# Standardising tiles 3 and 4 on VectorE and turning both ahead of the first product, in a two-layer graph network kernel

## The edit

Tile 3 is standardised by VectorE instead of ScalarE at both ends, so that GpSimd makes a shift for tiles 0 to 2 only. TensorE turns tiles 3 and 4 one after the other, ahead of both halves of the first product; the spare matmuls around them are placed and counted otherwise, and in the expert layer they write another bank. In the expert layer VectorE makes the projection's low part after the turned tiles' low parts; of the five bias additions one stands between the two standardisings, one behind the copies of the rows, and three in the stage of the heads.

```diff
--- before.py
+++ after.py
@@ -183,15 +183,16 @@
     nc.vector.tensor_single_scalar(w.mv[:, t, 1:2], w.mv[:, t, 1:2], eps, ALU.add).then_inc(done, 1)
 
 
-def tile_deviations(nc, own, w, var_ready, done):
-
-    for t in range(T - 1):
+def tile_deviations(nc, own, w, var_ready, done, shifts=T - 1):
+
+    for t in range(T):
         own.eng.wait_ge(var_ready, t + 1)
-        own.add(nc.gpsimd.tensor_tensor(w.rstd[:, t:t + 1], w.mv[:, t, 1:2], w.minus_half[:, t:t + 1], ALU.pow))
-        own.settle()
-        nc.gpsimd.tensor_scalar(w.shift[:, t:t + 1], w.mv[:, t, 0:1], w.rstd[:, t:t + 1], -1.0, ALU.mult, ALU.mult).then_inc(done, 1)
-    own.eng.wait_ge(var_ready, T)
-    nc.gpsimd.tensor_tensor(w.rstd[:, T - 1:T], w.mv[:, T - 1, 1:2], w.minus_half[:, T - 1:T], ALU.pow).then_inc(done, 1)
+        ins = nc.gpsimd.tensor_tensor(w.rstd[:, t:t + 1], w.mv[:, t, 1:2], w.minus_half[:, t:t + 1], ALU.pow)
+        if t < shifts:
+            own.add(ins)
+            own.settle()
+            ins = nc.gpsimd.tensor_scalar(w.shift[:, t:t + 1], w.mv[:, t, 0:1], w.rstd[:, t:t + 1], -1.0, ALU.mult, ALU.mult)
+        ins.then_inc(done, 1)
 
 
 def last_standardize(dve, nc, own, w, src, dst, rstd_ready, done):
@@ -1053,6 +1054,12 @@
         sp.dma_start(b1[:], inp[pre + "router_b1"].rearrange("(p a) -> p a", a=1)).then_inc(g.gate_in[layer], 16)
 
 
+def add_output(dve, nc, g, t):
+
+    dve.wait_ge(g.entries[1].xn, t + 1)
+    nc.vector.tensor_tensor(g.att[:, t], g.xn[:, t], g.bo[:], ALU.add).then_inc(g.out_free, 1)
+
+
 def spare_matmuls(nc, g, bank, n):
 
     for _ in range(n):
@@ -1163,7 +1170,7 @@
                 for m in (WV, WO, WK, WQ):
                     pool_eng.wait_ge(g.head_w_hi[m], 1)
                     rest(nc.gpsimd, head_wgt[m], g.head_raw[m]).then_inc(g.head_w_lo[m], 1)
-                tile_deviations(nc, own, g, tile_var, tile_rstd)
+                tile_deviations(nc, own, g, tile_var, tile_rstd, EARLY)
 
         @block.vector
         def _(dve):
@@ -1319,25 +1326,24 @@
                 for t in range(T):
                     add_last(t)
             else:
-                dve.wait_ge(g.proj_hi, 1)
-                nc.vector.tensor_tensor(projT[1], aux[:].rearrange("p (k m) -> p k m", k=KB), projT[0].bitcast(F32), ALU.subtract).then_inc(g.proj_lo, 1)
                 for t in range(T):
                     add_last(t)
                     last_variance(t)
+                dve.wait_ge(after.xn, EARLY)
+                tile_standardize(nc, own, g, g.x1, g.xn, EARLY, tile_rstd, after.xn)
                 dve.wait_ge(g.bias_in, 48)
-                dve.wait_ge(after.xn, EARLY)
-                for t in range(EARLY):
-                    nc.vector.tensor_tensor(g.att[:, t], g.xn[:, t], g.bo[:], ALU.add).then_inc(g.out_free, 1)
-                last_standardize(dve, nc, own, g, g.x1, g.xn, tile_rstd, after.xn)
+                add_output(dve, nc, g, 0)
+                tile_standardize(nc, own, g, g.x1, g.xn, T - 1, tile_rstd, after.xn)
                 split_early_low(dve, nc, g, after)
                 for t in range(EARLY, T):
                     split_late_low(dve, nc, g, after, t)
+                dve.wait_ge(g.proj_hi, 1)
+                nc.vector.tensor_tensor(projT[1], aux[:].rearrange("p (k m) -> p k m", k=KB), projT[0].bitcast(F32), ALU.subtract).then_inc(g.proj_lo, 1)
                 own.add(nc.vector.tensor_copy(g.xn_parts[0][:], g.xn[:]))
                 own.settle()
                 own.add(rest(nc.vector, g.xn_parts, g.xn))
                 own.settle()
-                for t in range(EARLY, T):
-                    nc.vector.tensor_tensor(g.att[:, t], g.xn[:, t], g.bo[:], ALU.add).then_inc(g.out_free, 1)
+                add_output(dve, nc, g, 1)
 
         @block.scalar
         def _(act):
@@ -1397,7 +1403,6 @@
                 for t in range(1, EARLY):
                     standard(t)
                 split_early_high(act, nc, g, after)
-                standard(EARLY)
                 for t in range(EARLY, T):
                     split_late_high(act, nc, g, after, t)
 
@@ -1506,19 +1511,17 @@
                         at = HB_AT + (i * KB + k) * H
                         mm = nc.tensor.transpose(fm[0][:, 1, at:at + H], g.hb[:, i, k * P:(k + 1) * P], g.ident[0:H, 0:H])
                 mm.then_inc(g.hb_mm, 1)
-                pe.wait_ge(g.proj_lo, 1)
-                spare_matmuls(nc, g, aux, 5)
+                spare_matmuls(nc, g, fm[1][:, 0], 8)
                 pe.wait_ge(g.hb_ready, 1)
                 turn_early(pe, nc, g, after)
-                spare_matmuls(nc, g, aux, 4)
+                spare_matmuls(nc, g, fm[1][:, 0], 1)
                 pe.wait_ge(rt_free, (E + 1) * BANKS + T)
                 turn_late(pe, nc, g, after, T - 2)
-                for f in range(KB):
-                    first_product(pe, nc, g, after, 0, f)
+                spare_matmuls(nc, g, fm[1][:, 0], 2)
                 turn_late(pe, nc, g, after, T - 1)
-                spare_matmuls(nc, g, aux, 2)
-                for f in range(KB):
-                    first_product(pe, nc, g, after, 1, f)
+                for half in range(2):
+                    for f in range(KB):
+                        first_product(pe, nc, g, after, half, f)
 
         g.free = [(rt_free, (E + 1) * BANKS + T)]
 
@@ -1634,6 +1637,8 @@
             own.add(nc.vector.memset(g.xn_parts[0][:, :, 0:1].bitcast(F32), 1.0))
             own.add(nc.vector.memset(g.xn_parts[1][:, :, 0:1].bitcast(F32), 0.0))
             own.settle()
+            for t in range(2, T):
+                add_output(dve, nc, g, t)
             key_bias(0)
             first_qk_low(1, 0)
             first_qk_low(1, 1)
@@ -1905,6 +1910,7 @@
             for f in range(KB):
                 project(0, f, WQ)
             pe.wait_ge(consts, 7)
+            pe.wait_ge(g.proj_lo, 1)
             with pe.Fori(0, H - 1) as h:
                 head(h)
             head(H - 1, last=True)
@@ -2089,7 +2095,9 @@
                 nc.vector.tensor_tensor(g.x1[:, t], g.x1[:, t], rt[v % 3][0:R, 0:D], ALU.add).then_inc(row_added, 1)
                 dve.wait_ge(row_added, v + 1)
                 tile_variance(nc, own, g, g.x1, t, 1e-5, tile_var)
-            last_standardize(dve, nc, own, g, g.x1, g.xn, tile_rstd, entry.xn)
+            dve.wait_ge(entry.xn, EARLY)
+            for t in range(EARLY, T):
+                tile_standardize(nc, own, g, g.x1, g.xn, t, tile_rstd, entry.xn)
             split_early_low(dve, nc, g, entry)
             for t in range(EARLY, T):
                 split_late_low(dve, nc, g, entry, t)
@@ -2151,11 +2159,10 @@
             for t in range(EARLY):
                 standard(t)
             split_early_high(act, nc, g, entry)
-            standard(EARLY)
-            split_late_high(act, nc, g, entry, EARLY)
+            for t in range(EARLY, T):
+                split_late_high(act, nc, g, entry, t)
             act.wait_ge(row_lo, 2 * T + HB)
             whole_early(act, nc, g, entry)
-            split_late_high(act, nc, g, entry, T - 1)
             for t in range(EARLY, T):
                 whole_late(act, nc, g, entry, t)
 
@@ -2289,14 +2296,13 @@
             for u in (H3 + HB - 2, H3 + HB - 1):
                 pe.wait_ge(fm_free[u % 2], u // 2 + 1)
             turn_early(pe, nc, g, entry)
-            spare_matmuls(nc, g, aux, 4)
+            spare_matmuls(nc, g, aux, 1)
             turn_late(pe, nc, g, entry, T - 2)
-            for f in range(KB):
-                first_product(pe, nc, g, entry, 0, f)
+            spare_matmuls(nc, g, aux, 2)
             turn_late(pe, nc, g, entry, T - 1)
-            spare_matmuls(nc, g, aux, 2)
-            for f in range(KB):
-                first_product(pe, nc, g, entry, 1, f)
+            for half in range(2):
+                for f in range(KB):
+                    first_product(pe, nc, g, entry, half, f)
 
         g.free = [(tile_var, T)]
 
```

## The computation

```python
# x: 625 nodes x 256; 20000 edges src -> dst
xn = layernorm(x)
x = x + L0_gnn(xn, src, dst) + L0_mix(xn)
x = x + L0_ffn(layernorm(x))              # 8 experts, softmax gates
xn = layernorm(x)
x = x + L1_gnn(xn, edges) + L1_mix(xn)    # graph convolutions; kernel attention, 8 heads
x = x + L1_ffn(layernorm(x))              # 6 experts, the best two of each row

def layernorm(x, eps=1e-5):
    m, v = mean(x, -1), var(x, -1)
    return (x - m) / sqrt(v + eps)

def L1_mix(x):                            # the parts that stand behind the first of the two ends
    q, k = (x @ Wq + bq) * scale, (x @ Wk + bk) * scale
    phi = lambda a: exp(a @ proj.T - 0.5 * sum(a * a)) / sqrt(256) + 1e-6
    ...
    attn_out = attn @ Wo + bo
    out1 = layernorm(x + attn_out)
```

## Where the time went without the edit

| | before |
|---|---|
| median of 3 runs | 678.16 us |
| the profiled execution's own time | 678.88 us |
| its span | 677.1 us |
| PE (TensorE matmul) busy | 657.6 us, 97% |
| DVE (VectorE) busy | 501.6 us, 74% |
| ACT (ScalarE) busy | 389.2 us, 57% |
| POOL (GpSimd) busy | 111.6 us, 16% |
| granted clock from 268 to 275 us | 0.81 |
| granted clock from 275 to 300 and from 586 to 610 us | 1.00 |
| one standardising, on ACT (L206) and on DVE (L212) | 0.60 and 0.41 us |
| three bias additions in a row (L1330) | 1.09 us |
| two bias additions in a row (L1340) | 0.76 us |
| the projection's low part (L1323), at 268.32 us | 0.68 us |

### Profiler output for the unedited kernel

One profiled execution on the slowest core, in us unless ns is written; L12 is line 12 of the kernel. 1 busy time (PEld: TensorE's weight loads), 2 busy tenths in 40 slices (PEclk: granted clock), 3 DMA queues, 4 the chain that ended last, 5 costly groups with the idle time before them and its releaser, 6 DMA issues.

```text
span 677.1 us, 12839 instructions
## 1 busy us (share of the span) xinstructions
PE 657.6 (97%) x4754; PEld 634.3 (94%) x4754; DVE 501.6 (74%) x1048; ACT 389.2 (57%) x662; POOL 111.6 (16%) x130
## 2 busy tenths in 40 slices
PE   8999999999999999899999999999999999999996
PEld 8999999899899998899999999999989789988996
DVE  7899999998566555788888888787746523748563
ACT  7867776998465655556647546555313242365551
POOL 1004022003153354200000000000003042123320
PEclk9999999999899998999999999999999999999998
DMA  4100002000352200211111111110027000042101
GB/s 134 29 1 1 2 1 75 1 1 1 95 191 76 61 18 1 71 32 42 51 46 39 54 46 39 45 42 30 1 68 218 10 9 1 0 129 61 45 1 39
DMA packets 32268, 30.66 MB, mean 45 GB/s; under 512 B 5058, under 2 KB 30329, under 8 KB 32228
## 3 DMA queue, kind: packets, MB, share of 16 engines
q1 hardware_dynamic: 32227, 30.13, 14.5%
HBM read 29.47 MB, written 0.65 MB: 44 GB/s over the span
## 4 chain that ended last, share of the span: by engine, by line
PE 46%; DVE 10%; issue 9%; POOL 4%; ACT 3%; DMA 1%; DVEq 0%; POOLq 0%; ACTq 0%
PE g_fm L139 16%; PE g_rt L139 11%; PE g_fm L1423 5%; PE g_rt L2204 4%; PE g_rt L1438 3%; PE g_fm L2179 3%; DVE heads_phi_k_lo L1672 2%; POOL ffn_w_lo L118 2%; POOL g_w_lo L118 2%; PE g_aux L1846 1%; DVE heads_q_sum L1611 1%; DVE heads_q_half L1614 1%; DVE heads_phi_k_hi L1670 1%; DVE heads_qT_lo L118 1%; DMA ffn_raw<-in_L_ffn_W 1%
## 5 line engine op out<-in xcount | busy, mean ns | idle before, releaser
L779 PE MATMUL g_fm<-count_src_space,count_dst_space 125*125 125x313 bf16 x640 | 108.4, 298 | 0.2 <-DVE count_src_space L488 0.2
L118 DVE TENSOR_TENSOR ffn_hid_lo<-ffn_hid,ffn_hid_hi 128x628 fp32r<-128x628 f32 x56 | 51.1, 915 | 55.6 <-ACT ffn_hid L1351 55.6
L779 PEld LDWEIGHTS g_fm<-count_src_space,count_dst_space 125*125 125x125 bf16 x640 | 86.3, 137 | 1.6 <-DVE count_src_space L488 0.8
L485 DVE TENSOR_SCALAR count_dst_space<-count_node_no,count_dst_f 125x626 bf16<-125x626 f16 x160 | 54.5, 378 | 0.1
L779 PE MATMUL g_rt<-count_src_space,count_dst_space 125*125 125x313 bf16 x160 | 47.7, 298 | 0.0
L1351 ACT ACTIVATE ffn_hid_hi<-g_fm,g_affine 128x628 fp32r<-128x628 f32 x32 | 28.0, 875 | 30.5 <-PE g_fm L1423 26.8
L664 ACT ACTIVATE count_src_space<-count_away,count_field,count_neg_field 125x314 bf16<-125x314 f16 x70 | 39.2, 638 | 0.0
L1989 POOL MEMSET g_edges<- 128x6 f32 x1 | 0.1, 105 | 225.6 <-DVE layer_att L1723 225.6
L118 POOL TENSOR_TENSOR ffn_w_lo<-ffn_raw,ffn_w_hi 128x512 fp32r<-128x512 f32 x19 | 26.4, 1392 | 51.9 <-DVE ffn_w_hi L1180 51.9
L656 ACT ACTIVATE count_away<-count_node_no,count_neg_column 125x314 f16<-125x314 f16 x70 | 32.9, 550 | 0.3
L488 DVE TENSOR_SCALAR count_src_space<-count_node_no,count_column,count_field 125x314 bf16<-125x314 f16 x90 | 32.3, 359 | 0.0
(11 more groups left out here) (451 smaller groups left out, 1914.1 us busy)
## 6 DMA issues: line engine op xcount, KB each, us to landing
first_w<-in_L_ffn_expert_w SPq DMA_DIRECT2D x9, 256.0 KB, 4.7
ffn_raw<-in_L_ffn_expert_w SPq DMA_DIRECT2D x9, 256.0 KB, 2.7
first_w<-in_L_ffn_W SPq DMA_DIRECT2D x8, 256.0 KB, 3.2
ffn_raw<-in_L_ffn_W SPq DMA_DIRECT2D x8, 256.0 KB, 3.7
first_head_raw<-in_L_mix_Wk SPq DMA_DIRECT2D x8, 256.0 KB, 2.7
first_head_raw<-in_L_mix_Wq SPq DMA_DIRECT2D x8, 256.0 KB, 2.8
first_head_raw<-in_L_mix_Wv SPq DMA_DIRECT2D x8, 256.0 KB
first_head_raw<-in_L_mix_Wo SPq DMA_DIRECT2D x8, 256.0 KB, 2.6
```

The source lines that it names most:

```text
L118: return engine.tensor_tensor(lo[at], whole[at], hi[at].bitcast(F32), ALU.subtract)
L485: ins = nc.vector.tensor_scalar(hot_dst[:, i, :], node_no[:], dst_f[:, c:c + 1], None, ALU.is_equal)
L779: mm = nc.tensor.matmul(cnt[t][0:R, 0:LO], hot_dst[:, i, t * R:(t + 1) * R], hot_src[:, i, 0:LO], start=first, stop=last)
```

## A guess before measuring

Chains across the engines at both ends were taken to bound TensorE's start, with later stages mostly TensorE's. Convolution 1.85 plus expert layer 1.25 made 3.1 us, less 0.2 for additions in the heads: 675.3 us, range 674.3 to 676.9.

## Timing with the edit

The kernel now needs 0.57% less time.

The kernel after takes 674.47 us, median of 7 runs (672.91 to 676.39), against 678.16 us before (677.38 to 678.61, 7 runs). The ratio is 0.9943, with a 95% interval of 0.9930 to 0.9956: 3.7 us by the medians, 3.9 by the ratio. The profiled execution took 676.05 us with a span of 673.3 us.

The account below looks back on a forecast made before the run.

Parts of the forecast that it names:

- The mechanism: At both ends, chains across the engines set TensorE's start; a shorter tail should shift everything behind it, 3.1 us less 0.2.
- the convolution's term: Convolution's end: low part 0.83 us earlier plus 1.04 us for turning tile 4 in the copies' wait, together 1.85 us.
- the expert layer's term: Expert layer's end: 0.35 us from an earlier low part plus 0.88 us for the turning between the halves, taken as 1.25.
- moving the projection's low part gives nothing: Expert layer: its 0.68 us on VectorE filled a wait for TensorE, so removing it there gains nothing.
- the 0.2 us held back: Heads: three more bias additions (1.1 us) end just before TensorE's key sums are ready, losing at most some 0.2 us.
- 0.83 forecast: Convolution's end: with both late tiles on VectorE, its low part and TensorE's low pass start 0.83 us earlier.
- 1.04 forecast for the turning between the halves: Convolution's end: turning tile 4 after the first half cost 1.04 us, which now falls into the wait for ScalarE's copies.
- 0.35 to 0.4: Expert layer's end: low part starts at 277.05 instead of 277.46, 0.4 us earlier, of which 0.35 was counted.
- The 0.1 us held back for the eight spare matmuls: Expert layer's end: the eight spare matmuls end where the turning starts, or 0.1 us later.
- 0.88 was forecast for the turning between the halves: Expert layer's end: the turning between the halves goes away, gaining 0.88 us.
- a fall of TensorE's clock through the row of turnings: Both first products: 24 matmul pairs lose about 0.15 us each (3.6), additions delay VectorE's chain 1.7: 680.4 us; slower: 0.04.

## Looking back

### Why the forecast direction held and the gain was larger than forecast

**Main cause.** TensorE comes to the second half of the first product earlier at both ends, because VectorE standardises tiles 3 and 4 while ScalarE copies the early tiles, and tile 4 is turned in that wait and not between the halves. From the last deviation to the next stage's first copy it takes 4.47 us instead of 6.12 at the expert layer and 4.71 instead of 6.64 at the convolution: 1.65 + 1.93 = 3.58 us of the measured 3.7 (ratio 0.9943, 0.9930 to 0.9956). With the convolution's end changed alone, only its span moved (6.64 to 4.72); with the expert layer's end alone, only the other (6.12 to 4.46). The forecast was 678.2 - 2.9 = 675.3 us in a range of 674.3 to 676.9. 674.47 was measured, and the ratio, 678.16 x 0.9943 = 674.29 us, puts it at the range's low edge: the gain was sized 0.8 to 1.0 us too small. The mechanism and the convolution's term were right. The steps that failed are the size of the expert layer's term (1.25 us forecast, 1.65 measured) and the claim that moving the projection's low part gives nothing (0.37 us at the full clock); the 0.2 us held back was mostly not lost either. With these the chains give 1.59 + 1.93 = 3.5 us in the profiled pair, and 3.9 where the experts' last sums run at the full clock.

**The convolution's end, forecast at 1.85 us.** Right: the profile has 1.93. VectorE's early low part, and with it TensorE's pass over it, starts 0.82 us earlier (0.83 forecast; 594.66 against 595.93, less the 0.45 us by which this end came earlier anyway). From that pass's start to the next stage's first copy it takes 1.11 us less (3.49 before, 2.38 after; 1.04 forecast for the turning between the halves), and with the turning put back between the halves 1.12 us returned.

**The expert layer's end, forecast at 1.25 us.** Here the sum was too small: 1.65 us were measured in the profile, and 2.01 us between two executions with the full clock. Three terms were off. First, the early low part came forward by 0.67 us and not by 0.35 to 0.4: tile 4's standardising began 0.04 us after the deviation ended, where 0.16 had been allowed, and the low part followed its start by 0.33 us where 0.46 had been allowed. The 0.1 us held back for the eight spare matmuls ahead of the turning was not needed in this profile, and with five of them the end takes 4.47 us as well. But they are not always free: in the profiled execution with the turning put back between the halves, TensorE came late from slow sums, the eight stood ahead of the turning, and the low part began 0.61 us later. Second, from the low part's pass to the first copy it took 0.98 us less (3.36 before, 2.38 after), where 0.88 was forecast for the turning between the halves, read from matmul to matmul (280.66 - 279.78). Third is the next point.

**"Moving the projection's low part gives nothing."** This step failed. It was read from one profile, in which the clock was at its lower level during the experts' last sums, so that TensorE was late and the 0.68 us on VectorE fell into a wait for it. That wait is 0.81 us with the low part moved, and 0.21 us of it were left with the low part in place. With the full clock and the low part in its old place VectorE's first addition began 1.39 us after the last sums, and with it moved 1.01 us; the last deviation came after 7.93 and 7.56 us. The move is worth 0.37 us in such executions and nothing in the profiled pair. The 7.93 rest on one execution, the 7.56 on four.

**The 0.2 us held back for the three bias additions in the heads.** Mostly not needed: 1.65 us of lead at the heads' first key copy are 1.59 at the convolution's last sums. Of the five additions the placing of two mattered: with three between the standardisings the span was 4.94 us instead of 4.47.

**The rival, a fall of TensorE's clock through the row of turnings, with the additions holding up the heads (680.4 us).** It did not come: the granted clock is 1.00 from 272 to 286 and from 586 to 602 us in the profile after, and the lead of 1.65 us was not lost in the heads. Its price was too low, too: near 182 us, where the clock was 0.50, two pairs of matmuls over 314 columns started every 1.05 us instead of every 0.58, so that a pair lost 0.23 us and not 0.15. The clock acts elsewhere, and by chance: in the profiled pair a longer stretch at 1.2 GHz near 180 us cost the kernel after 1.58 us (0.40 us early ahead of it, 1.18 late behind it), and one that fell on the program's last sums cost the kernel before 1.5 us.

**What stays open.** Over 71 runs, fitted at equal clock, the change is worth 4.0 us of time and 4.4 us of the core's span, each give or take 0.4. The time outside the span is 1.7 us in every run before and 1.7 to 2.9 us after, and no run shows why. The two ends alone, 2.1 and 2.3 us of time by the same fit, are known to 0.4 and 0.6 us. So whether the last tenths beyond the 3.9 us of the chains are real stays open.

### What to carry to other kernels

Where one engine makes the last rows ready, and another has copies to do first, give the rows to the engine that is free and turn them in the wait that is there anyway; what stands between two halves of a product costs nearly its full length: 1.00 and 1.15 us from weight load to weight load here, and 0.98 and 1.11 us were won. Before a small operation is called hidden, see at which clock the profile caught the engine that hides it: the 0.81 us of waiting that hid the projection's low part at 1.2 GHz were some 0.3 us at 2.4 (an estimate: 0.68 us of work less the 0.37 us that it cost). And compare kernels by spans between two marks in the trace as well as by their times, when chance stretches of lower clock are as large as the gain.

### What the runs showed of the hardware

- The granted clock falls to 0.5 for some stretches in single executions of one program (near 183, 269 and 668 us in the profile before), and where they fall differs from execution to execution: the mean of a run is 0.988 to 0.999. What TensorE did before differs as well: it had been idle for 1.26 us up to 178.96 us, ahead of the first stretch, and is shown busy for all of the 4 us from 662 to 666 us, ahead of the last. Each 0.001 went with 0.38 us, and the stretch on the program's last sums alone was worth 1.5 us.
- With the convolution's end changed alone the kernel came out 3.85 us faster by the medians, although its chain gained 1.92 us. Its 4 runs had a mean clock of 0.9978 against 0.9930 in the runs of before beside them, which at 0.38 us for each 0.001 makes 1.8 us.
- Spare matmuls can land on the path when the clock was low ahead of them: eight of them (2.05 us) started 1.96 us before the last deviation instead of 2.60, and the turning behind them then set ScalarE's copies.
- Slow sums cost less where VectorE's additions and variances follow them: eight pairs of matmuls that took 1.53 us longer at the lower clock put off the experts' last deviation by 0.66 us.
